# A decoder layer with 160 experts: fixed home pages of two experts with 64 rows each, four experts' weights to a transfer, four pages of rows to a transfer

**Profile.** How to read it: one execution, slowest core, us unless ns; L and a number is a source line. 1 busy time by engine, 2 the same in 40 slices (tenths; PEclk the granted TensorE clock), 3 DMA queues, 4 the chain that set the end, 5 groups by cost and what they waited for, 6 DMA issues and landing times. The chain is left out here.

```text
span 1309.3 us, 17283 instructions
## 1 busy us (share of the span) xinstructions
PE 896.1 (68%) x4098; PEld 607.0 (46%) x4098; DVE 524.1 (40%) x1271; ACT 428.5 (33%) x946; POOL 386.9 (30%) x391
## 2 busy tenths in 40 slices
PE   8458889899769792763830047786877677787192
PEld 4324444444247471451620036665766566665172
DVE  2155665566132761653644112232222222222087
ACT  4305555555532511322110013333333333343111
POOL 4000000000000027054062725555555555555200
PEclk9858998889979896896775558889888988888697
DMA  7999999999511123111021658777777777765293
GB/s 217 263 239 330 334 319 309 312 320 329 217 36 45 49 78 111 49 70 71 17 97 60 223 165 246 224 231 216 236 246 241 228 250 225 218 203 181 101 421 120
DMA packets 116952, 256.88 MB, mean 196 GB/s; under 512 B 28562, under 2 KB 57146, under 8 KB 108496
## 3 DMA queue, kind: packets, MB, share of 16 engines
q1 hardware_dynamic: 96560, 219.08, 53.4%
q0 software_dynamic: 18240, 35.22, 7.4%
q10 hardware_dynamic: 2112, 2.10, 0.5%
HBM read 141.58 MB, written 129.89 MB: 207 GB/s over the span
## 5 line engine op out<-in xcount | busy, mean ns | idle before, releaser
L1458 POOL DMA_INDIRECT contributions<-e_y,e_dest x252 | 245.0, 972 | 229.9 <-ACT e_y L1445 162.4
L1378 PE MATMUL e_psg<-e_xt,e_w 128*128 128x128 f32 (+1 forms) x784 | 170.6, 345 | 83.9 <-DVE e_xt L1424 50.7
L1424 DVE COPY e_xt<-e_psx 128x256 f32<-128x256 f32 (+1 forms) x196 | 97.1, 500 | 294.1 <-PE e_psx L1367 189.7
L1590 POOL DMA_INDIRECT row_pool<-rows,places x128 | 125.9, 983 | 276.2 <-issue 161.4
L448 DVE TENSOR_REDUCE a_mx<-a_psS 128x2 f32<-128x1024 f32 x128 | 152.3, 1220 | 122.0 <-PE a_psS L333 120.9
L1387 PE MATMUL e_psy<-e_w,e_g 128*128 128x256 f32 x504 | 161.9, 425 | 35.0 <-ACT e_g L1438 21.9
L1378 PEld LDWEIGHTS e_psg<-e_xt,e_w 128*128 128x128 f32 x784 | 127.8, 215 | 100.7 <-DVE e_xt L1424 55.2
L425 ACT ACTIVATE a_e<-a_psT 128x512 f32<-128x512 f32 x256 | 132.0, 603 | 103.7 <-PE a_psT L355 103.4
L1445 ACT ACTIVATE e_y<-e_psy,e_weight 128x256 f32<-128x256 f32 x252 | 113.4, 473 | 100.9 <-PE e_psy L1387 57.8
L1367 PE MATMUL e_psx<-c_ident,e_x 128*128 128x128 f32 x504 | 94.8, 291 | 45.1 <-DMA e_x<-row_pool 45.1
L1438 ACT ACTIVATE e_g<-e_psg 128x128 f32<-128x128 f32 (+1 forms) x196 | 60.3, 308 | 199.0 <-PE e_psg L1378 128.3
(11 more groups left out here) (217 smaller groups left out, 967.2 us busy)
## 6 DMA issues: line engine op xcount, KB each, us to landing
row_pool<-fill SPq DMA_DIRECT2D x32, 1820.0 KB, 11.8
e_w<-w SPq DMA_DIRECT2D x196, 256.0 KB
e_x<-row_pool SPq DMA_DIRECT2D x140, 140.0 KB
c_c<-contributions SPq DMA_DIRECT2D x16, 1024.0 KB, 14.2
e_x<-row_pool SPq DMA_DIRECT2D x56, 280.0 KB
a_k<-k_parts SPq DMA_DIRECT2D x32, 256.0 KB
v_heads<-p_v SPq DMA_DIRECT2D x4, 1024.0 KB, 7.0
a_q<-q_parts SPq DMA_DIRECT2D x16, 256.0 KB
```

The source lines that it names most:

```text
L1378: last = nc.tensor.matmul(psG[:, f.k % 2, 0:n], W[:, f.slot, c * INTER:(c + 1) * INTER], XT[:, f.k % 2, c * n:(c + 1) * n], start=c == 0, ...
L1424: nc.vector.tensor_copy(XT[:, at.k % 2, 0:n], psX[:, at.k % 2, 0:n]).then_inc(xt_done, 1)
L1458: nc.gpsimd.indirect_dma_start(out=contrib, out_offset=bass.IndirectOffsetOnAxis(ap=dest[:, page(f) + k:page(f) + k + 1], axis=0), in_=Y[: ...
L1590: nc.gpsimd.indirect_dma_start(out=pool, out_offset=bass.IndirectOffsetOnAxis(ap=place[:, b % 2, t, k:k + 1], axis=0), in_=rows[:, b % 2, ...
```

**Timings so far.**

- time, median of 3 runs: 1317.9 us (1313.23 to 1323.56)
- the profiled execution's own time: 1311.13 us
- its span in the trace: 1309.3 us
- busy in the span: TensorE matmul, weight load: 896.1 us (68%), 607.0 us (46%)
- VectorE, ScalarE, GpSimd: 524.1 us (40%), 428.5 us (33%), 386.9 us (30%)
- moved by DMA: 256.88 MB, mean 196 GB/s

**Computes.**

```python
x = layernorm(x + attention(x))              # 16 heads, x is (4, 512, 256) float32
x = layernorm(x + cross_attention(x, ctx))
# the part that the change acts on, for T = 2048 tokens, 160 experts, top 8:
logits = x @ router_w.T + expert_bias
probs = sigmoid(logits)
top_w, top_idx = top_k(probs, 8)
top_w = top_w / (sum(top_w) + 1e-9) * 2.5
h1 = silu(einsum('th,eih->eti', x, w_gate))          # (160, T, 128)
routed = einsum('eti,ehi->th', h1 * combine.T[:, :, None], w_down)
shared = silu(x @ w_gate_shared.T) @ w_down_shared.T
x = layernorm(x + routed + shared)
```

**Change tried.** The list of entries is replaced by a fixed order. An expert's home holds 64 rows instead of 128, and one home page of 128 rows holds the homes of two experts; all 80 such pages are always computed. Rows past 64 go to units of 256 rows as before. A round has 16 entries (8 home pages, 8 units, in the order `h h u h h u h h u h h u u u u u`); ten rounds always run, and four-unit tails run when there are more than 80 units. A home page is gated by four matmuls over halves of the array's columns, with the rows as the stationary operand, so its hidden values are turned once more on TensorE and copied by VectorE before two down matmuls. Home weights come four experts to a transfer of 1 MB, the first four transfers issued in `mix`. Rows are placed in the pool so that one transfer brings four pages with 4,480 bytes in a run, and VectorE picks per group of four pages. The pool grows from 53,248 to 57,344 rows, and its zero fill with it. PSUM gets one more pair of banks and the step from gate to down one more stage.

```diff
+HOME = 64
+TEAM = P // HOME
+PART = 4
 UNIT = 2 * P
-UNITS = TOKENS * TOP_K // (P + 1) + 1
-LATER = EXPERTS * P
+HOMES = EXPERTS // TEAM
+UNITS = EXPERTS + (TOKENS * TOP_K - EXPERTS * (HOME + 1)) // UNIT
+UNITS += UNITS % 2
+LATER = EXPERTS * HOME
 POOL_ROWS = LATER + UNITS * UNIT
 FILLS = 32
 FILL_ROWS = POOL_ROWS // (FILLS * P)
-assert FILLS * FILL_ROWS * P == POOL_ROWS
+assert FILLS * FILL_ROWS * P == POOL_ROWS and FILL_ROWS % 2 == 0
 CODES = D + TOP_K
 NAMES = CODES + TOP_K
 ROW = NAMES + TOP_K
 FAR = float(1 << 17)
 BIG = float(1 << 20)
 FIELD = 1 << 16
-FIRST, MORE = 5, 2
-ENTRIES = FIRST + MORE
-SLOTS = FIRST + 2 * MORE
-LISTED = 8
-HALVES = 2
-RING_E = HALVES * ENTRIES
-PAGES_E = HALVES * SLOTS
-BODIES = 32
-KIND = (0, 1, None, 2, 3, None, 4)
-PLACE_OF = (0, 1, FIRST, 2, 3, FIRST + 2, 4)
-COLUMN = (0, 1, FIRST, 2, 3, FIRST + 1, 4)
+ORDER = "h h u h h u h h u h h u u u u u".split()
+ENTRIES, TAIL = len(ORDER), 4
+ROUND_HOMES, ROUND_UNITS = ORDER.count("h"), ORDER.count("u")
+ROUNDS = HOMES // ROUND_HOMES
+TAILS = -(-max(UNITS - ROUNDS * ROUND_UNITS, 0) // TAIL)
+GROUP = 4
+HOME_GROUPS, UNIT_GROUPS = ROUND_HOMES // GROUP, ROUND_UNITS // 2
+GROUPS = HOME_GROUPS + UNIT_GROUPS
+TEAMS = ROUND_HOMES * TEAM // PART
+LISTED = 256
+WN = DC * INTER + D
...
-                        sp.dma_start(pool[bass.ds(row, FILL_ROWS * P)].rearrange("(p k) r -> p (k r)", p=P),
-                                     fill[:]).then_inc(pool_filled, 16)
+                        sp.dma_start(pool[bass.ds(row, FILL_ROWS * P)].rearrange("(p j k) r -> p j (k r)", p=P, j=2),
+                                     repeated(fill[:], 1, 2)).then_inc(pool_filled, 16)
...
             load_a(1)
+            for j in range(TEAMS):
+                tables.load_team(sp, teams, j, j)
...
-            sp.wait_ge(tables_done, 1)
-            for h in range(HALVES):
-                listed = tables.half(h)
-                for j in range(ENTRIES):
-                    tables.load_weights(sp, w, h * ENTRIES + j, listed[COLUMN[j]])
...
-                    do(nc.vector.tensor_scalar(rest[:], count[:], -float(P), 0.0, ALU.add, ALU.max))
+                    do(nc.vector.tensor_scalar(rest[:], count[:], -float(HOME), 0.0, ALU.add, ALU.max))
...
-                    do(nc.vector.tensor_scalar(place[:, u_], k8[:], -1.0, FAR, ALU.mult, ALU.add))
+                    do(nc.vector.tensor_scalar(line[:], k8[:], -1.0, FAR, ALU.mult, ALU.add))
                     do(nc.vector.tensor_copy(rows[:, u_, :, CODES:NAMES], slots[:]))
                     sync()
                     do(nc.vector.tensor_scalar(slots[:], slots[:], float(S * TOP_K), None, ALU.add))
+                    do(nc.vector.tensor_scalar(line_p[:], line[:], P - 1, 2, ALU.bitwise_and, ALU.logical_shift_left))
+                    do(nc.vector.tensor_scalar(line_k[:], line[:], 7, GROUP - 1, ALU.logical_shift_right, ALU.bitwise_and))
+                    do(nc.vector.tensor_scalar(line[:], line[:], ~(GROUP * P - 1), None, ALU.bitwise_and))
+                    sync()
+                    do(nc.vector.tensor_tensor(line_p[:], line_p[:], line_k[:], ALU.bitwise_or))
+                    sync()
+                    do(nc.vector.tensor_tensor(place[:, u_].bitcast(I32), line[:], line_p[:], ALU.bitwise_or))
+                    sync()
...
+        self.team = sb("t_team", [P, HOMES], I32)
...
+        self.W = sb("e_w_teams", [P, TEAMS, PART, WN], F32)
+        self.team_in = [ctx.enter_context(nc.semaphore(f"e_team_in{r}")) for r in range(TEAMS)]
...
+    def load_team(self, sp, teams, slot, g):
+        return sp.dma_start(self.W[:, slot], teams[bass.ds(g, 1)].rearrange("a p j n -> (a p) j n")).then_inc(self.team_in[slot], 16)
...
+        W = sb("e_w", [P, ROUND_UNITS, WN])
+        X, Y = sb("e_x", [P, GROUPS * GROUP, ROW]), sb("e_y", [P, GROUPS * GROUP, D])
+        weight, dest = sb("e_weight", [P, GROUPS * GROUP]), sb("e_dest", [P, GROUPS * GROUP], U32)
+        same, chosen_w, chosen_d = (sb(f"e_{n}", [P, GROUP, TOP_K]) for n in ("same", "chosen_w", "chosen_d"))
+        slot = sb("e_slot", [P, GROUP])
+        XT, G, HT = sb("e_xt", [P, 2, DC * 2 * P]), sb("e_g", [P, 4, 2 * P]), sb("e_ht", [P, 4, P])
...
+        def run(eng, step, drain=0):
+
+            more = eng.value_load(tables.more[0:1, 0:1], min_val=0, max_val=TAILS)
+            for k in range(ENTRIES):
+                step(Spot(0, k))
+            with eng.Fori(0, ROUNDS - 1) as i:
+                for k in range(ENTRIES, 2 * ENTRIES):
+                    step(Spot(i, k))
+            with eng.Fori(0, TAILS) as j:
+                with eng.If(j < more):
+                    for k in range(TAIL):
+                        step(Spot(j, k, tail=True))
+            for k in range(drain):
+                step(Spot(more, k, tail=True, past=True))
             return more
...
+            def load_group(at, g):
+                if g < HOME_GROUPS:
+                    row = (at.uses() - 1) * (HOME_GROUPS * GROUP * P) + g * (GROUP * P)
+                elif at.tail:
+                    row = at.i * (TAIL * UNIT) + (LATER + (ROUNDS * ROUND_UNITS + (at.index - 1) - (ROUND_UNITS - TAIL)) * UNIT)
+                else:
+                    row = (at.uses() - 1) * (ROUND_UNITS * UNIT) + (LATER + (g - HOME_GROUPS) * 2 * UNIT)
+                sp.dma_start(X[:, g * GROUP:(g + 1) * GROUP],
+                             pool[bass.ds(row, GROUP * P)].rearrange("(p k) r -> p k r", k=GROUP)).then_inc(x_in[g], 16)
+
+            def load_unit(at):
+                e = listed[at.index - (ROUND_UNITS - TAIL if at.tail else 0)]
+                sp.dma_start(W[:, at.index], w[bass.ds(e, 1)].rearrange("a p n -> (a p) n")).then_inc(w_in[at.index], 16)
+
...
+                g = at.group()
+                if last_of[g] == at.at:
+                    sp.wait_ge(turned, at.n - (at.per - 1))
+                    sp.sem_inc(loading, 1)
+                    sp.wait_ge(picked, Spot(at.i, at.k - at.at + first_of[g] - at.per, at.tail).done(firsts_at) + 1)
+                    sp.sem_inc(loading, 1)
+                    load_group(at, g)
+                if not at.home() or last_of_team[at.team()] == at.at:
+                    sp.wait_ge(downed, at.n - (at.per - 1))
+                    sp.sem_inc(loading, 1)
+                    if at.home():
+                        tables.load_team(sp, teams, at.team(), (at.uses() - 1) * TEAMS + at.team())
+                    else:
+                        load_unit(at)
...
+            def gate_home(f):
+
+                pe.wait_ge(team_in[f.team()], 16 * f.uses())
+                for c in range(DC):
+                    for j in range(TEAM):
+                        rows = slice(HOME * j, HOME * (j + 1))
+                        last = nc.tensor.matmul(psG[rows, f.at % 2, 0:INTER], XT[:, f.at % 2, c * P + HOME * j:c * P + HOME * (j + 1)],
+                                                Wt[:, f.team(), (f.index * TEAM + j) % PART, c * INTER:(c + 1) * INTER],
+                                                start=c == 0, stop=c == DC - 1)
+                last.then_inc(gated, 1)
+
+            def turn_home(f):
+                pe.wait_ge(silu_done, f.n + 1)
+                m = f.done(homes_at)
+                if not f.fixed or f.index >= 2:
+                    pe.wait_ge(ht_done, m - 1)
+                nc.tensor.transpose(psH[:, f.index % 2, 0:P], G[:, f.at % 4, 0:INTER], ident[:]).then_inc(h_turned, 1)
+
...
+            def down_home(f):
+                pe.wait_ge(ht_done, f.done(homes_at) + 1)
+                for j in range(TEAM):
+                    rows = slice(HOME * j, HOME * (j + 1))
+                    last = nc.tensor.matmul(psY[rows, f.at % 2, 0:D], HT[:, f.at % 4, rows],
+                                            Wt[:, f.team(), (f.index * TEAM + j) % PART, DC * INTER:], start=True, stop=True)
+                last.then_inc(downed, 1)
...
+                if at.exists() and not at.past:
+                    turn(at)
...
+                    (gate_home if f.home() else gate_unit)(f)
...
+                    (down_home if f.home() else down_unit)(f)
...
+                g, c = at.group(), at.done(firsts_at)
+                pages = slice(g * GROUP, (g + 1) * GROUP)
...
+                    dve.wait_ge(x_in[g], 16 * at.uses())
+                    nc.vector.tensor_tensor(same[:], X[:, pages, NAMES:ROW].bitcast(I32), repeated(e, 2, TOP_K),
...
+                f = at.back(2)
+                if f.exists() and f.home():
+                    dve.wait_ge(h_turned, f.done(homes_at) + 1)
+                    if not f.first(4):
+                        dve.wait_ge(downed, f.n - 3)
+                    nc.vector.tensor_copy(HT[:, f.at % 4], psH[:, f.index % 2, 0:P]).then_inc(ht_done, 1)
...
-            fill = heads.enter_context(nc.sbuf_tensor("fill", [P, FILL_ROWS * ROW], F32))
+            fill = heads.enter_context(nc.sbuf_tensor("fill", [P, FILL_ROWS // 2 * ROW], F32))
...
```

(171 more changed lines are left out.)

243 lines of the change are left out of this document (83 added, 160 removed).

**Estimate beforehand.** The prediction took stalls from row waits, above floors of 320 us (GpSimd) and 322 us (TensorE), to hold the experts' stage. Sum: 1318 - 50 (stage) + 10 (fill, skipped tails and integer steps) = 1278 us, range 1238 to 1325.

**Outcome.** Run time went down by 0.85%.

The kernel after takes 1303.1 us, the median of 17 runs (1294.2 to 1311.2), against 1314.6 us for the kernel before in the same series (17 runs). The ratio is 0.9915, 95% interval 0.9889 to 0.9942: faster by 0.8%, 11.5 us, where 3% and 1278 us were forecast. It lies within the range, but the gain is under a third of the forecast one.

The account below looks back on a forecast made before the run.

Parts of the forecast that it names:

- these stalls should mostly go: Experts' stage: with picks waiting for one group of four pages, stalls mostly vanish; stage 45 to 55 us less.
- GpSimd's idle 162 us: Experts' stage before: GpSimd idles 162 us for ScalarE's pages, in a chain starting at the pick's 50 us row waits.
- The count of pages: Experts' stage after: 70 to 80 units, so ten rounds, at most one tail; 240 pages, 305 us of GpSimd.
- The term for the fill: Attention: 4.6 MB more zero fill while DMA is at 1.00 costs 14 us at most, likely 5.
- The bound by DMA: Experts' stage after: about 114 MB takes 342 us at 333 GB/s, or 380 us at nine tenths of it.
- The base of the stage: Experts' stage before: its 252 pages took roughly 440 us, 1.75 us each.
- The rival, half-width matmuls that don't overlap: Experts' home pages: TensorE takes 2.6 us each, stage 440 us or more, time 1330; slower by over 1% had 0.14.
- The prediction's own paces of TensorE: Experts' stage: TensorE's steady pace gives 322 us before, and 350 us after if halves overlap.

**Why the prediction was wrong.**

**The outcome and its main cause.** The change gained 11.5 us (ratio 0.9915) where 40 were forecast, and so came out within 1%, which was given a chance of 0.13. The experts' stage, before and after, is paced by signals of TensorE that reach VectorE and ScalarE late, up to 5.4 us after the profile has the work ended, and that did so in every kernel with GpSimd's indirect scatters of the pages and in none without them. The change keeps these scatters. The lag of a copy or a silu is its start minus the latest end of all that it waits for; summed over the stage, the lags are 122 us on VectorE and 119 us on ScalarE after, 111 and 93 us before. With the scatters replaced by plain stores in the kernel after, one page behind the other and so not at their tokens' places, the lags fell from 122 and 119 us to 7 and 8, the stage from 446 to 338 us and the time from 1303.1 to 1198.7 us; in the kernel before the same edit gave 1173.7 us, from 1314.0.

**The step that failed: "these stalls should mostly go", 45 to 55 us off the stage.** The prediction took GpSimd's idle 162 us for the end of a chain that begins where VectorE waits for the rows of a whole half. That wait did go, from 50.0 us to nothing, but the pace only went from 1.83 to 1.80 us a page. The time moved into the other kind of wait: VectorE's waits for signals that no work had just given rose from 54.7 to 108.1 us for the copies of turned rows. The kernel before with plain stores shows how little waits for rows can cost: it keeps 62.8 us of them and still has TensorE busy 36.7 of 40 us in a window of its stage, and a stage of 327 us. They lay beside work that was queued elsewhere. What they were worth beside the scatters, no run shows apart.

**What the gain is made of.** The stage went from 472 to 446 us. Twelve pages fewer at 1.83 us are 22 us; the rest of the 25.5 us is the slightly better pace, less 4 us more at the stage's two ends. The count of pages, 240 without a tail, was forecast rightly, and it was the part that paid. Of the stage's 25.5 us, 14.7 were lost again ahead of it.

**The term for the fill, "14 us at most and likely 5".** It was mis-sized: 12 us. With the fill alone put back to 13 rows of each partition in one run, from 14 rows in two pieces, the time fell from 1303.1 to 1291.6 us, and in eight profiles the kernels with 14 rows reach the first turn of normalised rows, behind attention, 12 us later in the mean than those with 13 (391.9 against 379.9 us). DMA is at 1.00 of its time during attention, and nearly all of the 4.6 MB at 333 GB/s, 14 us, came through to the end, though TensorE was busy 37.7 of 40 us there. The loads of attention share the queue with the fill; that they waited behind it is the likely way, and no view here shows it.

**The bound by DMA, 342 to 380 us.** It wasn't reached, and its rate was too low. With three quarters of the later weights left out the time stayed at 1304.5 us at 168 GB/s, and with plain stores the stage ran at up to 415 GB/s, over the 333 that were read off attention, where most of the bytes are the fill, a store to DRAM. The two stretches differ in direction and in sizes, and no run tells these apart; the rate of a full stretch is no bound for a stretch of another kind.

**The base of the stage.** It was taken as 440 us, from round bounds; from the first load of rows to the first load of the sum it is 472. That error is in the level, not in the difference.

**The rival, half-width matmuls that don't overlap, 1330 us.** They overlap. (Its sum doesn't come out either: 80 home pages at 2.6 us and 80 units at 2.5 are 408 us, not 440.) At full clock, with plain stores, the gates of a home page occupy TensorE 53.1 us / 80 = 0.66 us in eight instructions of half the columns, where a home's gate before took 89.7 / 140 = 0.64. Still, TensorE's work grew: 24 more units, and a turn of 24.0 / 80 = 0.30 us for each home page. Under the late signals this hardly shows (computing the home page as one expert gave 12.4 us); without them it does: with plain stores TensorE is busy 40.0 of 40 us after and 36.7 before, the stage is 338 us against 327, and the change is a loss of 2.2%, 25 us, of which the fill is about 12. The prediction's own paces of TensorE, 322 us for the kernel before and 350 for the kernel after, come close to these stages of 327 and 338 us: TensorE's part was priced well, but it wasn't what held the stage.

**What stays open.** How a scatter makes the signals late, and whether the signals are held back or the matmuls themselves are done later than the profile models them. It isn't that GpSimd issues one transfer per page, since plain stores by GpSimd gave 1201.9 us with lags of 7 and 8 us. The indirect form, its scattered rows and its skipped rows were not tried apart.

**What to carry to other kernels.**

Where no engine is full and GpSimd scatters, compare the start of a waiting instruction with the end of everything that it waits for, before any wait is called the limit; if it starts late against all of them, fewer waits for data only move the time. Price a wait by a run that takes the suspected pacemaker away on both sides, since a change can gain under one limit and lose under the next. And 8% more of a background fill counted nearly in full here, 12 of 14 us, because the DMA engines were already at 1.00.

**What the runs showed of the hardware that was not expected.**

- Signals of matmuls arrived late against the modelled ends of the matmuls, up to 5.4 us in the kernel after, once five within 0.2 us, while GpSimd made indirect scatters one behind the other. SyncE, which waits for TensorE's down matmuls before it reloads a buffer, saw it too: between 800 and 1200 us of the kernel after 106.9 us of its waits are of the kind "remote", with plain stores none. In the stretch shown, the signals of the other two engines were on time: ScalarE's at 1005.31 for a page that ended at 1005.30, VectorE's at 1007.01 for a copy that ended at 1007.00. With plain stores the largest lag was 0.2 us in the kernel after. VectorE's instructions took no longer beside the scatters: its copies out of PSUM of 128x256 took 424 ns in the kernel before and 424 with plain stores, its multiplications of the picks, which read two operands in SBUF, 193 and 185 ns in the kernel after, and 192 and 184 with plain stores. The Trainium skill, "GPSIMD Engine Reference", section "Specifications", says that GpSimd shares its SBUF interfaces with VectorE, with contention where a VectorE instruction runs in a 2-port mode or has two SBUF inputs; the unchanged times of the multiplications show none of it here.
- Loads with stores beside them moved 415 GB/s at a DMA share of 1.04, the zero fill into DRAM with attention's loads beside it 333 GB/s at 1.00. Rows in runs of 1,120 and 2,240 bytes and weights in 2,048 (the kernel before with plain stores) still gave 398 GB/s, so the longer runs of the change come with 4% more rate at most.
- Freed of the late signals, TensorE held the granted clock at 1.00 through windows in which it was busy 36.7 to 40.0 of 40 us; with them it was busy 32.2 to 34.1 us of 40 and the clock stood at 0.91 to 0.96 in most windows of the kernel after.
